# A fused two-layer kernel: its first 512 tokens as two chunks of 256, and new tables of positions

## The diff under test

The first 512 tokens of the first sequence are worked as two chunks of 256 tokens, so that this sequence takes five chunks (256, 256, 512, 512, 512) and the second still four of 512. The two short chunks have 16 pairs of scans each, as every chunk has, at half the width. All position tables are replaced by new ones for nine chunks. No function changes, and the arithmetic of each token is the same.

```diff
-CHUNKS = (4, 4, 4, 4, 4, 4, 4, 4)
+CHUNKS = (2, 2, 4, 4, 4, 4, 4, 4, 4)
...
 POOL_PRE = (
-    10.5, 27.333, 42.5, 56.5, 75.25, 91.5, 112.5,
+    9.667, 25.667, 43.5, 59.5, 74.5, 91.5, 108.333, 125.5,
 )
...
 DVE_PRE = (
-    4.5, 7.5, 11.8, 12.5, 18.333, 21.25, 28.1, 28.4, 32.5, 39.167, 43.5, 46.2, 49.75, 52.5, 59.6, 60.75, 67.2,
...
+    2.5, 11.2, 11.4, 11.6, 18.667, 21.5, 28.125, 28.25, 33.667, 38.333, 43.375, 45.333, 50.75, 55.2, 60.333,
...
 PE_LIFE = (
-    (17.667, 20, 21.4, 21.8, 22.2, 22.6, 25.222, 25.444, 25.889, 26.111, 26.333, 26.556, 26.778, 29.333, 29.667,
...
+    (17.667, 21.5, 22.5, 25.182, 25.364, 25.545, 25.727, 26.091, 26.273, 26.455, 26.636, 26.818, 29.667, 34.2,
...
 DVE_LIFE = (
-    (18.667, 21.5, 21.75, 24.5, 28.2, 28.5, 28.6, 28.7, 28.8, 28.9, 30.5, 32.25, 35.5, 37.5, 38.5, 39.333, 39.833,
...
+    (18.333, 24.333, 24.667, 27.5, 28.5, 28.625, 28.75, 28.875, 30.5, 34.5, 36.5, 38.167, 38.667, 40.333, 40.667,
...
```

More of the change, by code:

```diff
@@ L49 @@
 POOL_WEIGHTS = (
-    24.667, 26.5,
+    9.333, 17.667,
 )
 POOL_PRE = (
-    10.5, 27.333, 42.5, 56.5, 75.25, 91.5, 112.5,
+    9.667, 25.667, 43.5, 59.5, 74.5, 91.5, 108.333, 125.5,
 )
 POOL_LIFE = (
[L56 to L63, removed]
+    (17.333, 23.5, 25.333, 31.5, 44.333,),
+    (32.5, 40.5, 42.5, 44.667, 56.5,),
+    (49.5, 57.5, 63.5, 68.5, 78.5,),
+    (69.5, 73.5, 80.5, 90.5, 101.667,),
+    (85.5, 91.25, 91.75, 108.667, 122.667,),
+    (101.333, 111.5, 114.5, 122.333, 138.667,),
+    (120.5, 123.5, 128.5, 141.333, 145,),
+    (138.333, 141.667, 144.25, 144.5, 145.5,),
+    (144, 144.75, 145.25, 145.75, 146,),
 )
 ACT_WEIGHTS = (
-    3.333, 3.667, 8.5, 13.25, 13.75,
+    4.25, 4.5, 4.75, 11.167, 11.667,
 )
 ACT_PRE = (
-    2.333, 2.667, 7.5, 9.5, 12.5, 13.5, 17.5, 21.5, 24.667, 26.5, 28.75, 32.667, 36.333, 39.875, 42.6, 44.571,
-    49.5, 52.5, 55.667, 59.2, 60.833, 67.2, 69.25, 72.5, 75.6, 76.556, 81.667, 84.25, 89.143, 91.429, 93.167,
-    98.833, 100.857, 104.4, 108.333, 110.6,
[3 rows of a table added]
 )
 ACT_LIFE = (
[25 rows of a table removed]
[26 rows of a table added]
 )
 PE_WEIGHTS = (
-    2.2, 2.6, 2.8, 10, 10.5,
+    2.333, 2.5, 2.667, 6, 9.4,
 )
 PE_PRE = (
[3 rows of a table removed]
[4 rows of a table added]
 )
 PE_LIFE = (
[34 rows of a table removed]
[36 rows of a table added]
 )
 DVE_SUMS = (
-    11.6, 17.5, 28.3, 32.75, 43.167, 49.375, 60.5, 65.333, 76.5, 82.25, 91.2, 98.571, 106.833, 115.333, 123.444,
-    132.5,
+    11.8, 17.5, 28.375, 32.5, 43.5, 49.667, 57.333, 65.333, 73.333, 82.75, 92.125, 97.714, 107.333, 116.556,
+    124.286, 130.75, 138.8, 145.25,
 )
 DVE_WEIGHTS = (
-    -0.5, 9.5, 11.2, 11.4, 13.5,
+    -0.5, 4.5, 6.5, 9.5, 13.5,
 )
 DVE_PRE = (
-    4.5, 7.5, 11.8, 12.5, 18.333, 21.25, 28.1, 28.4, 32.5, 39.167, 43.5, 46.2, 49.75, 52.5, 59.6, 60.75, 67.2,
-    68.75, 75.25, 76.333, 82.125, 86.625, 91.4, 94.333, 98.286, 101.25, 107.8, 109.833,
+    2.5, 11.2, 11.4, 11.6, 18.667, 21.5, 28.125, 28.25, 33.667, 38.333, 43.375, 45.333, 50.75, 55.2, 60.333,
+    61.091, 66.5, 69.333, 75.6, 77.667, 81.333, 83.375, 92.25, 92.875, 96.19, 96.524, 107.667, 108.2, 114.75,
+    116.222, 124.429, 125.25,
 )
 DVE_LIFE = (
[19 rows of a table removed]
[21 rows of a table added]
 )
```

## What the kernel has to compute

```python
def ssm(x):                                   # selective scan, 16 states per channel
    x_in = x @ w_in
    dt_low, Bm, Cm = split(x_in @ w_x, [64, 80])
    dt = softplus(dt_low @ w_dt + b_dt) * (DT_MAX - DT_MIN) + DT_MIN
    A = -exp(A_log)
    def step(h, (dtt, ut, bt, ct)):           # one token after the other
        dA = dtt[:, :, None] * A
        inp_term = einsum('bdn,bn,bd->bn', dA, bt, ut)
        h = exp(dA) * h + inp_term[:, None, :]
        return h, einsum('bdn,bn->bd', h, ct) + Dp * ut
    return scan(step, zeros, ...)

x = layernorm(x + ssm(x))
# base matrix + shared low rank + 6 routed low-rank experts, the top 2 by a softmax gate
x = layernorm(x + lora_moe(x))
# causal attention, 16 heads whose queries and keys are all the same 16 shared columns
x = layernorm(x + (softmax(causal(share @ share.T * 0.25)) @ v) @ Wo + bo)
# sum over two chosen experts of  v_k * relu(x @ wi.T + (x @ A_k.T) @ B_k.T) @ wo.T
x = layernorm(x + two_expert_ffn(x))
```

## Where the time went without the edit

| | |
|---|---|
| median of 3 runs | 859.21 us |
| lowest to highest | 857.61 to 859.36 us |
| the profiled execution: time, span | 855.0 us, 853.1 us |
| mean granted TensorE clock | 0.95 |
| busy share of the span: TensorE, VectorE, ScalarE, GpSimd | 88%, 71%, 54%, 48% |

### Its profile

The page is one execution under the profiler, slowest core; times in us unless marked ns, Lnnn a source line. Parts: engine busy times, 40 slices in busy tenths (PEclk is TensorE's granted clock), DMA queues, the critical chain, the costliest instruction groups (busy, mean ns, idle before and its releaser), DMA issues.

```text
span 853.1 us, 11054 instructions
## 1 busy us (share of the span) xinstructions
PE 750.4 (88%) x3862; PEld 529.5 (62%) x3862; DVE 603.2 (71%) x1074; ACT 457.0 (54%) x780; POOL 405.3 (48%) x326
## 2 busy tenths in 40 slices
PE   5767567779989899999999999999999997999685
PEld 2322143457747666676757777766786887878574
DVE  1668787899799969888976888999974533371122
ACT  1464545485637665749636576577564344423232
POOL 3375767685737285656556476458632020001000
PEclk9879688989999999999999999999999998999798
DMA  7855743644635454446333554535310000000000
GB/s 205 232 136 136 207 130 108 184 136 130 157 82 144 115 161 124 124 114 185 102 86 100 166 144 124 152 99 163 111 49 2 0 2 25 1 1 26 0 1 25
DMA packets 53339, 89.29 MB, mean 105 GB/s; under 512 B 6738, under 2 KB 14020, under 8 KB 53284
## 3 DMA queue, kind: packets, MB, share of 16 engines
q1 hardware_dynamic: 49060, 84.40, 35.6%
q10 hardware_dynamic: 4224, 4.19, 1.5%
HBM read 79.73 MB, written 8.85 MB: 104 GB/s over the span
## 4 chain that ended last, share of the span: by engine, by line
PE 59%; DVE 13%; ACT 8%; POOL 7%; issue 6%; DMA 5%; SPq 1%; ACTq 0%; POOLq 0%; DVEq 0%
PE gb L1180 11%; PE gb L1127 10%; POOL hst L589 5%; PE pb L931 4%; DVE hst L1395 4%; PE gb L900 4%; PE ys L985 4%; DMA bar<-dt_rows 4%; PE gb L902 3%; PE gb L901 3%; PE gb L1054 2%; PE gb L1040 2%; ACT rows_tm L734 2%; PE gb L1107 2%; PE gb L1082 2%
## 5 line engine op out<-in xcount | busy, mean ns | idle before, releaser
L589 POOL TENSOR_TENSOR hst<-hst,c_rep 128x1024 f32<-128x1024 f32 x128 | 302.5, 2366 | 33.2 <-DVE hst L1395 24.8
L1395 DVE TENSOR_TENSOR_SCAN hst<-bar,state,ib 128x512 f32<-128x512 f32 x192 | 232.2, 1262 | 12.9 <-ACT bar L725 10.6
L725 ACT ACTIVATE bar<-bar,a_nl 128x512 f32<-128x512 f32 x256 | 169.9, 715 | 35.1 <-DMA bar<-dt_rows 35.0
L1127 PE MATMUL gb<-vc,pring 128*128 128x257 f32 x544 | 130.0, 382 | 2.6 <-DVE rows_tm L1518 1.8
L1180 PE MATMUL gb<-w_out,mid 128*128 128x256 f32 x512 | 121.4, 382 | 0.0
L603 POOL TENSOR_TENSOR rstd<-veps,mhalf 128x4 f32<-128x4 f32 x24 | 24.3, 1012 | 183.7 <-DVE veps L1420 183.7
L1127 PEld LDWEIGHTS gb<-vc,pring 128*128 128x128 f32 x544 | 98.5, 190 | 15.9 <-issue 3.0
L1180 PEld LDWEIGHTS gb<-w_out,mid 128*128 128x128 f32 x512 | 93.7, 190 | 13.8 <-DVE mid L1527 1.7
L794 ACT ACTIVATE aring<-gb,absv 128x512 f32<-128x512 f32 x64 | 43.6, 684 | 87.5 <-PE gb L902 87.3
L1527 DVE SCALAR_TENSOR_TENSOR mid<-aring,sgn,gb 128x512 f32<-128x512 f32 x64 | 47.2, 740 | 57.0 <-ACT gb L799 42.1
L1395 DVE TENSOR_TENSOR_SCAN hst<-bar,ib 128x512 f32<-128x512 f32 x64 | 73.6, 1202 | 18.8 <-ACT bar L725 15.1
(11 more groups left out here) (201 smaller groups left out, 1164.9 us busy)
## 6 DMA issues: line engine op xcount, KB each, us to landing
bar<-dt_rows SPq DMA_DIRECT2D x256, 256.0 KB, 3.7
x_pre<-in_x SPq DMA_DIRECT2D x8, 512.0 KB, 4.8
dt_rows<-sp_a SPq DMA_DIRECT2D x16, 256.0 KB, 3.6
out_x<-rows_tm ACTq DMA_DIRECT2D x8, 512.0 KB, 2.9
b_sb<-bc_rows SPq DMA_DIRECT2D x7, 256.0 KB, 5.8
c_rep<-bc_rows SPq DMA_DIRECT2D x7, 256.0 KB, 6.2
vc<-in_w_i_t SPq DMA_DIRECT2D x1, 1024.0 KB, 5.2
w_out<-in_w_out_t SPq DMA_DIRECT2D x1, 1024.0 KB, 7.9
```

Source lines behind the costliest of these rows:

```text
L589: pool.tensor_tensor(h, h, c_rep[:, g % 2, 0:w].unsqueeze(1).to_broadcast([P, 2, w]), ALU.mult).then_inc(pr_ok, 1)
L725: nc.scalar.activation(h, h, ACT.Exp, scale=a_nl[:, w:w + 1]).then_inc(bar_ok, 1)
L1127: mm = nc.tensor.matmul(att(ql)[:, 0:D + 1], pring[:, k % 2, e * D + ql * P:e * D + (ql + 1) * P], vc[:, key_at(r, kt), :], start=(kt == 0 ...
L1395: V.tensor_tensor_scan(hst[:, k % RING, e, 0:cols(g)], bar[:, (g * TILES + o) % SLOTS, 0:cols(g)], ib[:, 0:cols(g)], 0.0 if starts(g) else ...
```

## Timing with the edit

Run time went up by 2.6%.

| | before | after |
|---|---|---|
| median | 859.29 us | 878.6 us |
| lowest to highest (4 runs each) | 857.61 to 859.39 us | 877.18 to 886.48 us |
| ratio, with its 95% interval | | 1.026 (1.0229 to 1.0291) |
| span of the profiled execution | 853.1 us | 875.4 us |

What follows compares the result with a forecast made beforehand. TensorE was taken as the limit from about 300 us, so only earlier time could be saved: 28 - 7 - 5 = 16 us, taken as 14 for idle left by normalisation chains, giving 845 us, range 829 to 861.

Steps and rivals of the forecast that it cites:

- the first transposes come about 28 us earlier: Chunk 0's 16 pairs at 256 tokens take about half the time, so its transposes start near 72 us, not 100.2.
- GpSimd's product as what paces the scans: In chunk 0, GpSimd's product paces the scans most: 2351 ns each, 3.7 us a pair, 59 us for 16 pairs.
- layer work would fill TensorE's idle time: Before about 300 us, chunk 0 brings some 30 us of layer work that fits into TensorE's idle time.
- The term for what is given back: Losses from one more chunk boundary and fixed costs of 16 more pairs, entered in the sum as 7 and 5 us.
- one more boundary: At the added chunk boundary, the next chunk's decay rows have half as much work to hide behind: 5 to 8 us.
- fixed costs: 16 more pairs on VectorE, GpSimd and ScalarE, and narrower matmuls on TensorE: 3 to 6 us, partly hidden.
- TensorE's 98.86 us of 100 from 300 us on: From about 300 us TensorE is the limit, so time can only come out of the stretch before.
- what the forecast booked as 28 us: The gain in the early stretch from chunk 0's first transposes, and so its layer work, starting 28 us earlier.
- The way to the other side: Delayed scans starve TensorE between 150 and 300 us and in-order engines meet waits: 866 us; slower had chance 0.15.

## Review

### Why the prediction was wrong

The main cause: cutting the first 512 tokens in two made their scans take longer, and the end of this kernel follows its scans and what stands in order with them. VectorE makes the product `ib` once for each chunk, right ahead of its first scan, so it marks where a chunk begins. By it the first 512 tokens take 96.5 us in two chunks (29.2 to 125.7 us) against 60.2 us in one (33.1 to 93.3 us), 36.3 us more. The scan of token 1024 then starts 29.3 us late, and the program ends 22.3 us late in span, 19.3 us in the median (878.6 against 859.3 us).

**That the first transposes come about 28 us earlier, because a short chunk takes half the time, was near in number and wrong in its reason.** They start at 77.1 and not at 100.2 us, 23.1 us earlier. But the first short chunk took 43.9 us (29.2 to 73.1 us) and not half of 60.2. Its length gave 16.3 of the 23.1 us (60.2 - 43.9); 3.9 us came from its `ib` product standing earlier (29.2 against 33.1 us) and 2.9 us from a shorter way from the chunk's end to the transposes (4.0 against 6.9 us). The forecast took GpSimd's product as what paces the scans. A product did fall from 2351 to 1268 ns, but all 32 of them kept GpSimd busy for only 40.6 of 96.5 us: they did not set the pace.

**That layer work would fill TensorE's idle time failed.** From 50 to 100 us TensorE was busy 32.55 us after the change and 32.42 us before, both at a granted clock of 0.76. The layers' matmuls in that stretch came to 5.6 us, and other work in it shrank by about as much: the sums over the states, pushed back with the scans, from 10.7 to 8.1 us, and the weights' preparation, of which a part now ran earlier, from 5.7 to 3.0 us. After 200 us it lacked work instead: busy 41.1 of 50 us from 200 to 250 us, where it had been 48.0, and 94.4 of 100 us from 300 to 400 us, where it had been 98.9.

**The term for what is given back was the step that sank the sum.** It was put at 7 us for one more boundary and 5 us for fixed costs, 12 us in all. The trace shows 32.4 us at token 512, or 36.3 us counted from the first chunk's own start: 13.8 us in the first short chunk (43.9 against half of 60.2) and 22.6 us in the second (52.7). The wait that the 7 us stood for, ScalarE's for the repeated decay rows, hardly grew: 20.3 us while the first 512 tokens are scanned, 17.0 us before. What was left out is what the chunk cannot halve, the layers and the preparation beside the scans. What the runs tell of the parts:

- Narrow instructions: 5.4 us. With the eight long chunks kept and only the first chunk's decays, scans and products halved, the next chunk started 5.4 us later and the kernel took 863.27 against 857.96 us. This agrees with the 3 to 6 us that the forecast gave for fixed costs, though TensorE's narrower sums, which it counted in, were not part of the run. A scan of 256 tokens takes 669 ns and one of 512 takes 1203 ns, so 135 ns of each are fixed (1203 - 669 = 534 for 256 tokens; 669 - 534 = 135). The Trainium skill (VectorE: DVE Perf Modes, section The TRN2 errata) says of VectorE's operations that read SBUF that they are slower than specified by a fixed cost per instruction, not by a factor. The trace agrees in kind: 135 ns of a scan do not change with its width.
- The first chunk's layers between the second chunk's scans: 14.4 us up to the second last pair. With those layers moved behind, the second chunk reached that pair in 32.5 us and not in 46.9. Over the whole second chunk it was 4.5 us less (48.2 against 52.7), as the moved layers then stood beside its last two pairs. No layers stand beside the first short chunk, so they can explain none of its 13.8 us.
- The remaining 16.5 us (36.3 - 5.4 - 14.4, if the parts add) were not isolated. The trace points to the second preparation, and this part is argued, not shown: VectorE, which runs in order, waits 12.8 us for evictions of the preparation (`yres`) and 4.0 us for another of its steps (`ACT sp_a`) while the first 512 tokens are scanned, where it waited 0.7 us for the former before. With the layers moved behind, the waits for those evictions were still 11.9 us, so they are not a price of the layers alone. Its waits in that time, after:

```profile
DVE sp_a L1380 <- ACT yres L710: 12.8, 3, 6.1
DVE hst L1403 <- PE ys L993: 5.8, 3, 3.0
DVE hst L1403 <- ACT bar L733: 5.0, 3, 3.3
DVE sp_a L1372 <- ACT sp_a L702: 4.0, 1, 4.0
```

and before (line waited for, us in total, times, longest):

```profile
DVE hst L1395 <- ACT bar L725: 11.1, 3, 6.3
DVE hst L1395 <- PE ys L985: 3.6, 2, 2.1
DVE sp_a L1372 <- ACT yres L702: 0.7, 1, 0.7
```

The preparation is a chain over all engines, and the second short chunk prepares a long one beside scans of half the length. In VectorE's timeline after the change, no scan starts between 104.3 and 119.1 us:

```profile
104.28 0.67 DVE L1380 TENSOR_TENSOR sp_a<-pb,sp_a 128x512 f32<-128x512 f32 x1
111.07 0.69 DVE L1380 TENSOR_TENSOR sp_a<-pb,sp_a 128x512 f32<-128x512 f32 x1 [6.11 <-ACT yres L710]
...
114.86 1.14 DVE L1513 TENSOR_SCALAR mhl<-m 128x2 fp32r<-128x2 f32 x1
...
119.14 2.66 DVE L1403 TENSOR_TENSOR_SCAN hst<-bar,state,ib 128x256 f32<-128x256 f32 x4 [2.95 <-PE ys L993]
```

What VectorE waits for in this stretch stands in TensorE's timeline:

```profile
105.33 1.11 PE L1020 MATMUL gb<-ident,rows_tm 128*128 128x128 f32 x4 [4.89 <-ACT rows_tm L742]
106.23 3.62 PE L939 MATMUL pb<-x_pre,w_in 128*128 128x512 f32 x4
...
116.24 0.38 PE L1100 MATMUL gb<-ident,mhl 128*2 128x128 f32 x2 [2.07 <-DVE mhl L1514]
...
117.99 1.94 PE L993 MATMUL ys<-hst,sel 128*32 128x256 f32 x16
```

TensorE waits 4.9 us for a layer norm of the first chunk, then runs the preparation's projections, then goes through the first chunk's scores and maxima, and only then sums the states. The scans have five buffers of states and cannot go on without that sum. Layers and preparation are both chains of short steps from engine to engine. In a long chunk they have 16 pairs of about 2.5 us of pure scanning to hide behind, in a short one 16 of about 1.4.

A further step was missing from the reasoning: TensorE's 98.86 us of 100 from 300 us on was taken to mean that the scans had slack there. With a hold of 17.1 us in the DMA queue of the kernel before, and nothing else changed, the scan of token 1024 started 14.7 us later and the span grew by 16.9 us. That hold also stopped layer norms which stood behind the held decays on ScalarE (TensorE waited 15.1 us for one), so it shows the weight of the common order and not of the scans alone. In nine kernels, all but the one that mixes two sets of positions, the time from that scan to the end lay within 688.1 to 690.6 us with eight chunks and within 681.4 to 684.7 us with nine. A high busy share did not mean slack in the other stream, since both stand in one fixed order.

Of the 29.3 us at token 1024 the changed kernel wins 7.0 us back (688.4 - 681.4). So what the forecast booked as 28 us, layer work done early, shows in the rest of the program as no more than these 7.0 us. Whether that work or the new positions earn them is open; the positions of before, moved on by 16 pairs, take 11.8 us more than the new ones for the same rest (693.2 against 681.4 us).

**The way to the other side was named, priced too low and placed in part wrongly.** The prediction gave 866 us to the case in which late scans starve TensorE between 150 and 300 us, behind a chance of 0.15 for slower. The kernel took 878.6 us. TensorE was not starved from 150 to 200 us (busy 43.9 against 41.1 us), but from 200 to 250 us, and again from 300 to 400 us, where the forecast had counted it as the limit.

### What to carry to other kernels

Before cutting the first piece of a pipeline shorter, list what stands beside the recurrence in one piece (the next piece's preparation, the layers of the piece before, the exchange through memory) and ask which of it halves too: here the scans nearly halved (1203 to 669 ns each) and the waits for what stands beside them grew. Find the stream that the end follows by holding it for some microseconds and looking at what comes out; a busy share near 1 of another engine doesn't tell. Look, too, at what else such a hold stops, since in-order engines hold all that stands behind. Idle time of an engine early on is worth something only if the work that fills it doesn't stand in program order ahead of the recurrence.

### What the runs showed that was not expected

- In the kernel before, a second buffer for x was worth 5.6 us (852.75 against 858.34 us, ratio 0.9929, 0.9904 to 0.9953). Before, the DMA queue waited 8.2 to 12.0 us near the end of each chunk, up to the sixth, for that buffer to come free. With short chunks the same buffer brought nothing measurable.
- A load of repeated decay rows took 2.6 us from issue to landing for 128 KB and 3.7 us for 256 KB, so half the tokens do not take half the time. The Trainium skill (SBUF — State Buffer, section The DMA setup-cost knee) puts the part that does not scale with bytes at roughly 2 us. The traces agree in kind: by these two sizes it would be 1.5 us (3.7 - 2.6 = 1.1 us for 128 KB more, and 2.6 - 1.1).
- After the change four projections on 512 tokens took 3.62 us at 106 us, at a granted clock of 0.50, the level of 1.2 GHz, soon after TensorE had waited 4.9 us for a layer norm. Four of the same shape at 91 us had taken 1.88 us at 1.00, the level of 2.4 GHz; the forecast had taken 615 ns each as the best, and here it is 470. The two stretches in the trace:

```profile
91.00:93.00 2.00, 2.00 (x9) 1.04 (x8) 1.47 (x3) 2.00 (x7) 0.02 (x1) 1.00 0.01 2
...
106.00:110.00 4.00, 4.00 (x8) 1.90 (x7) 0.00 (x0) 0.88 (x3) 2.32 (x2) 0.50 0.00 0
```

  A mean granted clock of 0.76 from 50 to 100 us is a mix of the two levels. It was 0.76 before the change too, so bringing layer work forward did not raise it.
